# Attention denominators as extra columns of the value operand, divided out in rows of queries, in a three-stage decoder kernel

**Profiler page.** The page is one execution under the profiler, slowest core; times in us unless marked ns, Lnnn a source line. Parts: engine busy times, 40 slices in busy tenths (PEclk is TensorE's granted clock), DMA queues, the critical chain, the costliest instruction groups (busy, mean ns, idle before and its releaser), DMA issues.

```text
span 734.2 us, 20169 instructions
## 1 busy us (share of the span) xinstructions
PE 636.4 (87%) x7760; PEld 519.2 (71%) x7761; DVE 437.5 (60%) x817; ACT 275.5 (38%) x322; POOL 217.0 (30%) x270
## 2 busy tenths in 40 slices
PE   5767999989899999875178999999999899999993
PEld 4554676757676767543167888889888889889892
DVE  7258478787878788856625543746446354643431
ACT  2327344444444444432023434424343252522220
POOL 5012214242524243534311122222223223222222
PEclk9989899999999999967579999999999999999998
DMA  8200010101015101001523341534325243111110
GB/s 288 84 1 30 2 35 18 56 19 47 25 56 188 37 9 37 24 23 44 158 80 77 110 122 29 154 77 136 88 32 185 36 136 90 29 27 32 29 27 8
DMA packets 32220, 49.29 MB, mean 67 GB/s; under 512 B 4304, under 2 KB 25680, under 8 KB 32176
## 3 DMA queue, kind: packets, MB, share of 16 engines
q1 hardware_dynamic: 20192, 31.87, 12.8%
q0 software_dynamic: 9232, 14.19, 9.5%
q10 hardware_dynamic: 2752, 2.63, 1.1%
HBM read 36.93 MB, written 12.67 MB: 68 GB/s over the span
## 4 chain that ended last, share of the span: by engine, by line
PE 69%; DVE 12%; issue 6%; ACT 6%; DMA 4%; POOL 2%; DVEq 1%; ACTq 0%; POOLq 0%
PE psum L996 24%; PE psum L1007 13%; PE psum L734 10%; PE psum L824 3%; PE psum L743 2%; PE psum L790 2%; DMA out_dram<-x,meta 2%; DVE rden L1190 2%; PE psum L725 2%; DVE wsplit L1239 2%; ACT wsplit L532 2%; PE psum L785 2%; PE psum L720 2%; PE psum L771 1%; PE psum L802 1%
## 5 line engine op out<-in xcount | busy, mean ns | idle before, releaser
L996 PE MATMUL psum<-v,wsplit 128*128 128x128 f16 x2496 | 145.5, 220 | 0.3 <-issue 0.2
L996 PEld LDWEIGHTS psum<-v,wsplit 128*128 128x128 f16 x2496 | 143.2, 99 | 1.5 <-issue 0.8
L1383 DVE TENSOR_TENSOR est<-psum,est 128x1024 f32<-128x1024 f32 x39 | 47.7, 1223 | 116.3 <-PE psum L996 116.1
L452 POOL DMA_INDIRECT out_dram<-x,meta x39 | 64.1, 1642 | 126.2 <-DVE x L1424 117.8
L1007 PE MATMUL psum<-wsplit,KS 128*128 128x256 f16 x624 | 72.5, 273 | 12.0 <-issue 8.2
L618 ACT ACTIVATE est<-psum 128x1024 f32<-128x1024 f32 x39 | 39.9, 1023 | 105.9 <-PE psum L996 105.9
L1007 PEld LDWEIGHTS psum<-wsplit,KS 128*128 128x128 f16 x624 | 58.9, 98 | 24.4 <-issue 17.9
L996 PE MATMUL psum<-xn,wsplit 128*128 128x128 f16 x1248 | 71.9, 219 | 1.8 <-issue 1.8
L996 PEld LDWEIGHTS psum<-xn,wsplit 128*128 128x128 f16 x1248 | 70.0, 98 | 4.5 <-issue 4.2
L1239 DVE SCALAR_TENSOR_TENSOR wsplit<-raw_w,wsplit 128x2048 f32 (+1 forms) x24 | 54.5, 2290 | 21.1 <-ACT wsplit L532 17.0
L446 POOL DMA_DIRECT2D xrec<-xs x41 | 23.6, 575 | 145.9 <-issue 142.2
(11 more groups left out here) (213 smaller groups left out, 1016.3 us busy)
## 6 DMA issues: line engine op xcount, KB each, us to landing
raw_w<-in_L_ffn_w_dram SPq DMA_DIRECT2D x24, 1024.0 KB, 5.4
xrec<-xs POOLq DMA_DIRECT2D x42, 130.0 KB, 2.4
cin<-in_ctx_dram SPq DMA_DIRECT2D x8, 256.0 KB, 2.8
xin<-in_x_dram SPq DMA_DIRECT2D x8, 256.0 KB, 3.1
out_dram<-x ACTq DMA_DIRECT2D x8, 256.0 KB, 2.2
out_dram<-x,meta POOLq DMA_INDIRECT x39, 3.8
xs<-padrec ACTq DMA_DIRECT2D x4, 130.0 KB, 3.1
xs<-padrec SPq DMA_DIRECT2D x4, 130.0 KB, 3.8
```

The source lines that it names most:

```text
L452: pool.indirect_dma_start(out=out_rows, out_offset=bass.IndirectOffsetOnAxis(ap=meta[k % UNROLL][:, 0:1].bitcast(U32), axis=0), in_=yw[k % ...
L996: last = nc.tensor.matmul(r[:, f * P:(f + 1) * P], w, rows_[:, kb, :], start=(kb == 0 and n == 0), stop=(kb == KB - 1 and n == 2))
L1383: V.tensor_tensor(h[:], ring[(2 * k + 1) % TURNS][:, :], su[:], ALU.mult).then_inc(S["h"], 1)
```

**Starting point.**

| | before |
|---|---|
| median of the timed runs | 740.06 us |
| profiled execution, its own time | 735.8 us |
| span in the profile | 734.2 us |
| PE busy | 636.4 us (87%) |
| PE weight loads busy | 519.2 us (71%) |
| VectorE busy | 437.5 us (60%) |
| ScalarE busy | 275.5 us (38%) |
| GpSimd busy | 217.0 us (30%) |
| chain that ended last | PE 69%, DVE 12%, issue 6%, ACT 6%, DMA 4% |

**Computes.**

```
x = x + retention(layernorm(x))
Q, K, V = heads(layernorm(x) @ wq.T), heads(ctx @ wk.T), heads(ctx @ wv.T)
Q, K = rotated(Q), rotated(K)
scores = einsum('bhqd,bhkd->bhqk', Q, K) / sqrt(16)
scores = where(causal, -inf, scores)
attn = softmax(scores, axis=-1)                      # the denominators: sums over k
x = x + einsum('bhqk,bhkd->bhqd', attn, V) @ wo_w.T + wo_b
logits = layernorm(x) @ gate_w                       # two of 8 experts for each row
for i in range(8):
    h = silu(xn @ w1[i]) * (xn @ w3[i])
    out = out + (h @ w2[i]) * weight_i
```

**Change tried.**

- The values and a block of ones become one operand of 32 columns for each head and block of keys (`vone`), so one matmul gives 16 sums of weighted values and 16 copies of the denominator, and `weighted_values` has half the matmuls.
- ScalarE copies the result out of PSUM (`pv0`, `pv1`). In the next call TensorE transposes it to rows of queries (`weighted_rows`, four transposes a group), VectorE takes the reciprocal of one column for each head and block and multiplies (`attention`, now of s3), TensorE transposes back (`attention_transposed`, four), ScalarE copies that out, and `proj` follows.
- The splits of expert 0's weights move from the second call into the first call and the start of the second; on VectorE `second_expert(0)` comes after the two calls of `attention`.
- In the expert phase TensorE keeps the table's number of a tile in a register from `up` to `down` and doesn't read it a second time.
- The load of experts from 2 on waits until the third tile of rows has been gathered.

```diff
 SECOND = [f"s{u}" for u in range(6)] + ["mT"] + [f"e{u}" for u in range(6)] + ["pv0", "pv1"]
-THIRD = ["proj", "x2nT", "gate", "pre"]
+THIRD = ["w0", "w1", "atT", "proj", "x2nT", "gate", "pre"]
...
-READ_OUT = {"ctxT": ["ctxT_sb"], "xnT": ["xnT_sb"], "k": ["k_read"], "vc": ["vpad"], "qT": ["qT_sb"],
+READ_OUT = {"ctxT": ["ctxT_sb"], "xnT": ["xnT_sb"], "k": ["k_read"], "vc": ["vone"], "qT": ["qT_sb"],
             "v": ["v_sb"], "aT": ["a_sb"], "kst0": ["kst0_sb"], "kst1": ["kst1_sb"], "oT": ["x1"], "x1nT": ["x1nT_sb"],
-            "q": ["q_read"], "qst0": ["qst0_sb"], "qst1": ["qst1_sb"], "mT": ["mT_sb"], "pv0": ["attn0"], "pv1": ["attn1"],
+            "q": ["q_read"], "qst0": ["qst0_sb"], "qst1": ["qst1_sb"], "mT": ["mT_sb"], "pv0": ["pv0_sb"], "pv1": ["pv1_sb"],
+            "w0": ["attn0"], "w1": ["attn1"], "atT": ["atT_sb"],
...
-        vpad = sb2("vpad", [P, TB * PAIRS, 2 * QUAD])
-        onepad = sb("onepad", [P, 2 * QUAD])
+        vone = sb2("vone", [P, TB * H, QUAD])
...
         est = [sb(f"est{i}", [P, 2 * BANK]) for i in range(2)]
-        rden, atT = sb("rden", [P, KB, T]), sb("atT", [P, KB, T])
+        pv = [sb(f"pv{g}_s", [P, 2 * T]) for g in range(2)]
+        rden, at_rows = sb("rden", [P, 2, TB * PAIRS]), sb("at_rows", [P, 2, TB, P])
+        atT = sb("atT", [P, KB, T])
...
-        def in_first_expert_body(s1, s2, s3):
-
-            return s1 and s2 and not s3
...
+
+            sp.wait_ge(loaded[2], 16)
...
                     link(nc.gpsimd.memset(rec[c][par][:, :, D + 2:REC], 0.0))
-            link(nc.gpsimd.memset(onepad[:], 0.0))
-            link(nc.gpsimd.memset(onepad[:].rearrange("p (u d) -> p u d", d=DK)[:, 0:4:3, :], 1.0))
...
             def body(s1, s2, s3, s0):
-                splits = in_first_expert_body(s1, s2, s3)
...
                     if isinstance(s1.b, int):
-                        act.wait_ge(S["vzero"], 2)
-                    nc.scalar.activation(vpad[s1.par][:].rearrange("p g (u d) -> p g u d", d=DK)[:, :, 0:4:3, :],
-                                         place("vc", s1.par).rearrange("p (g i d) -> p g i d", i=2, d=DK), ACT.Copy).then_inc(S["vpad"], 1)
+                        act.wait_ge(S["vones"], 2)
+                    nc.scalar.activation(vone[s1.par][:, :, 0:DK], place("vc", s1.par).rearrange("p (h d) -> p h d", d=DK),
+                                         ACT.Copy).then_inc(S["vone"], 1)
                     copy_out("xnT", s1, flat(xnT[s1.par][:]), KB * T, "xnT_sb")
+                if s3:
+                    copy_out("atT", s3, flat(atT[:]), KB * T, "atT_sb")
+                if s1:
...
                     round_turned(s1, "k")
-                    if splits:
-                        first_expert(0)
                     copy_out("qT", s1, flat(qT[s1.par][:]), KB * T, "qT_sb")
-                    if splits:
-                        first_expert(1)
...
                     copy_pairs(s1, "kst1", KS)
-                    if splits:
-                        first_expert(2)
+                    if s1.first:
+                        first_expert(0)
+                        first_expert(1)
...
                     copy_out("x1nT", s1, flat(xnT[s1.par][:]), KB * T, "x1nT_sb")
+                    if s1.first:
+                        first_expert(2)
...
                     exp(s2, 5)
+                if s2:
+                    copy_out("pv0", s2, pv[0][:], 2 * T, "pv0_sb")
...
                     copy_pairs(s1, "qst1", QS)
+                if s2:
+                    copy_out("pv1", s2, pv[1][:], 2 * T, "pv1_sb")
...
-                pe.wait_ge(S["vpad"], bt.c)
+                pe.wait_ge(S["vone"], bt.c)
...
                     for kb in range(TB):
-                        for w, at in ((vpad[bt.par], 0), (onepad, T)):
-                            for quad in range(4):
-                                o, hd = QUAD * quad, 2 * quad + i
-                                e0 = (3 * g + hd // 4) * 2 * BANK + hd % 4 * T if kb == 0 else (3 * g + 2) * 2 * BANK + hd * P
-                                value = w[:, kb * PAIRS + 4 * g + quad, i * QUAD:(i + 1) * QUAD] if at == 0 else w[:, i * QUAD:(i + 1) * QUAD]
-                                last = nc.tensor.matmul(r[o:o + QUAD, at + kb * P:at + T], value, exps[:, e0:e0 + T - kb * P],
-                                                        start=(i == 0 and kb == 0 and at == 0), stop=(i == 1 and kb == 1),
-                                                        skip_group_check=True)
+                        for quad in range(4):
+                            o, hd = QUAD * quad, 4 * i + quad
+                            e0 = (3 * g + i) * 2 * BANK + quad * T if kb == 0 else (3 * g + 2) * 2 * BANK + hd * P
+                            last = nc.tensor.matmul(r[o:o + QUAD, i * T + kb * P:(i + 1) * T], vone[bt.par][:, kb * H + 8 * g + hd, :],
+                                                    exps[:, e0:e0 + T - kb * P], start=(i == 0 and kb == 0), stop=(kb == 1),
+                                                    skip_group_check=True)
...
+
+            def weighted_rows(bt, g):
+
+                pe.wait_ge(S[f"pv{g}_sb"], bt.c)
+                r = unit(f"w{g}", bt)
+                for j in range(TB):
+                    for i in range(2):
+                        last = nc.tensor.transpose(r[:, (2 * j + i) * P:(2 * j + i + 1) * P],
+                                                   pv[g][:, i * T + j * P:i * T + (j + 1) * P], ident[:])
+                last.then_inc(S[f"w{g}_ps"], 1)
+
+            def attention_transposed(bt):
+                for g in range(2):
+                    pe.wait_ge(S[f"attn{g}"], bt.c)
+                r = unit("atT", bt)
+                for g in range(2):
+                    for j in range(TB):
+                        last = nc.tensor.transpose(r[:, g * T + j * P:g * T + (j + 1) * P], at_rows[:, g, j, :], ident[:])
+                last.then_inc(S["atT_ps"], 1)
...
                     scores(s2, 0)
+                if s3:
+                    weighted_rows(s3, 0)
...
                     scores(s2, 1)
+                if s3:
+                    weighted_rows(s3, 1)
...
                     scores(s2, 2)
+                if s3:
+                    attention_transposed(s3)
...
                 if s3:
-                    pe.wait_ge(S["attn0"], s3.c)
-                    pe.wait_ge(S["attn1"], s3.c)
+                    pe.wait_ge(S["atT_sb"], s3.c)
...
+
+            held = [pe.alloc_register(f"held{i}") for i in range(PE_UNROLL)]
+
+            def take_expert(sl, k):
+
+                count = expert_count(sl)
+                pe.reg_mov(held[k % PE_UNROLL], count)
+                return count
...
                 if k < SLOTS - LAG:
-                    hidden_products(sl + LAG, k + LAG, expert_count(sl + LAG))
+                    hidden_products(sl + LAG, k + LAG, take_expert(sl + LAG, k + LAG))
...
-                count = expert_count(sl)
+                count = pe.snap(held[k % PE_UNROLL])
...
             pe.wait_ge(S["tab"], 1)
-            hidden_products(1, 1, expert_count(1))
+            take_expert(0, 0)
+            hidden_products(1, 1, take_expert(1, 1))
...
             for par in range(2):
-                V.memset(vpad[par][:], 0.0).then_inc(S["vzero"], 1)
+                V.memset(vone[par][:], 1.0).then_inc(S["vones"], 1)
...
-                dve.wait_ge(S[f"pv{g}_ps"], bt.c)
-                r = place(f"pv{g}", bt.par)
-                then(V.reciprocal(rden[:, g, :], r[:, T:2 * T]), f"rden{g}", bt.c)
-                V.tensor_tensor(atT[:, g, :], r[:, 0:T], rden[:, g, :], ALU.mult).then_inc(S[f"attn{g}"], 1)
+                dve.wait_ge(S[f"w{g}_ps"], bt.c)
+                r = place(f"w{g}", bt.par).rearrange("p (n u) -> p n u", u=QUAD)
+                then(V.reciprocal(rden[:, g, :], r[:, :, DK]), f"rden{g}", bt.c)
+                if not bt.first:
+                    dve.wait_ge(S["atT_ps"], bt.c - 1)
+                V.tensor_tensor(at_rows[:, g].rearrange("p j (h d) -> p (j h) d", d=DK), r[:, :, 0:DK],
+                                rden[:, g, :].unsqueeze(2).broadcast_to([P, TB * PAIRS, DK]), ALU.mult).then_inc(S[f"attn{g}"], 1)
...
             def body(s1, s2, s3, s0):
-                splits = in_first_expert_body(s1, s2, s3)
-                if not s1 and not s2:
-                    second_expert(0)
...
                     normalise("ln1", s1, xin[p1], ag[p1], rs[p1], [xn[p1]], "xn")
+                if s2 and s2.first:
+                    first_expert(1)
+                    first_expert(2)
...
                     maximum(s2, 0)
+                if s3:
+                    attention(s3, 0)
...
                     maximum(s2, 1)
+                if s3:
+                    attention(s3, 1)
+                if not s1 and not s2:
+                    second_expert(0)
...
                     statistics("ln3", s3, x2, st3, ag3)
-                if splits:
-                    first_expert(0)
...
```

(12 more changed lines are left out.)

**After the run.** The edit saved 3.0% of the run time.

The changed kernel takes 716.25 us, the median of 4 runs (713.43 to 719.29), against 738.92 us before (735.6 to 740.18, 4 runs on the same chip). The ratio is 0.970, 95% interval 0.965 to 0.975: 22.7 us less by the medians. Forecast were 718 us, between 706 and 731 us.

The account below looks back on a forecast made before the run. TensorE was taken to bound each call's first half and nearly all the expert phase, with VectorE racing it at a call's end. Terms of -5, -2, -4, -3 and -8 us sum to -22 us: 718 us, range 706 to 731 us.

Parts of the forecast that it names:

- The attention in the calls: Pipeline calls: halved weighted values and a smaller reciprocal outweigh three added groups of transposes, about -5 us over the calls.
- strongest counter-case: Every call's first half: transposes wait on VectorE and ScalarE, +32 us in eight calls; down gaps stay; near 752 us.
- -2 us for the drain: Drain of the pipeline: two reciprocals stood before the last projection; -2 us more from the new attention.
- The splits of expert 0: Second call: 2.20 us of VectorE and 1.80 us of ScalarE leave its path for idle time, -4 us.
- The last scatter: End of the pipeline: with expert 2's loads held back the scatter falls from 7.65 to about 4.5 us, -3 us.
- The register: Expert phase, before down products: a kept register replaces the table read, part of TensorE's idle issue time, -8 us.

Follow-up runs that it names:

- light weight loads: Changed kernel loading only an eighth of each weight matrix for experts 2 to 7: 710.13 us; with the table also read twice, 721.22 us.

**Why the prediction came out right in size, and which of its steps missed.**

**The main cause.** The change saves 22.7 us by the medians (738.92 to 716.25 us), and in the profiled executions, whose spans differ by 16.5 us, all of it lies in the pipeline ahead of the experts. The largest single piece there is the move of the splits of expert 0's weights: the second call of the pipeline fell from 42.0 to 33.5 us, and with the splits alone put back it took 40.6 us and the whole kernel 725.81 us, 0.988 of the kernel before on the same chip, against 0.970 with the whole change. The new attention is next, 4 to 6 us: with the old attention alone put back the five full calls took 184.5 us against 179.2 to 181.8 us in the executions with the new one, and the kernel 0.980 of before. The kept register is worth as much as the splits by its ratio (0.987 with the table read a second time), and 11.1 us where weight loads are light (710.13 against 721.22 us), but in the profile gathers that come late and slower first tiles take it back: the expert phases of before and after are 361.1 and 362.7 us. The profiled execution after was the slowest of four, so at the median the expert phase may be some us shorter. The ratios of the kernels with one part undone don't add up to the whole (0.9, 1.7, 1.7 and, for the wait that holds the weight loads back, 1.4% against 3.0%), each being known to about half a per cent, and two of the parts meeting in the same late gathers.

**The attention in the calls.** Forecast were 1.4 us from halving the weighted values, a reciprocal down from 1.68 to about 0.2 us, 1.95 us more for transposes, and -5 us in all over the calls. Measured: 2.84 to 1.51 us for the values, 1.757 to 0.248 us for the reciprocal, 0.44 + 0.44 + 0.53 us for the transposes, 0.9 us less in each of five full calls (-4.4 us; 1.8 to 2.8 us by other executions with the new attention), and 0.7 us in the second. This step held, in kind more surely than in size. The forecast's strongest counter-case had the transposes waiting on VectorE and ScalarE in turn in every call, some 2 us each. In the full calls TensorE did not wait there: the transposes stand directly between scores and projections. In the drain, the last two calls, it did, 1.9 and 1.4 us for VectorE and 0.8 us for ScalarE. The forecast of -2 us for the drain left these waits out: they are 4.1 us, the waits for the old division were 4.6 us, and the old attention put back cost the drain 0.5 us.

**The splits of expert 0.** Forecast were -4 us, the 2.20 us on VectorE and 1.80 us on ScalarE that the chain of waits showed; measured, 7.1 us of the second call. This term was mis-sized. As waits the two pieces cost 2.9 us, since a part of them ran beside other work: up to the third of its six groups of shifted scores (scores with their maxima taken off) the call took 24.0 us with the splits and 21.1 us without. The step that failed is taking these waits for the whole cost. The other 4.2 us are TensorE's clock. Behind the waits, in which TensorE was busy for 3.28 of 6.30 us and last idle for 3.03 us, the granted clock of the next 10.40 us was 0.52, near the lower level (1.2 of 2.4 GHz), and the work from that third group to the end of the `q` rows (the projection of the queries) took 9.5 us instead of 5.3 us at 1.00. With the splits put back alone both numbers were there again, 24.0 and 9.5 us, the clock at 0.50. A look at the granted clock of that call before the change would have shown it. The Trainium skill, "TensorE: Matmul & The Clock Gate", section "Part 1: The HAM clock gate (the "warmup" mystery)", says that the throttled state is the default and that activity releases it; the trace agrees, with 0.52 behind the waits and 1.00 where they are gone.

**The last scatter.** Forecast was a fall from 7.65 us to about 4.5 us, -3 us, by holding back the weight loads of the later experts; it fell to 3.28 us, and without the hold it took 7.28 us. The step was right as far as it went, but it took the hold to be free. From the first to the tenth tile's `up` products the changed kernel takes 82.3 us, without the hold 78.6 us. Of these 3.7 us, 1.8 us stand at a late gather between the eighth and the ninth, which with an eighth of the load traffic is gone, and 1.4 us in the first tile, whose cause stays open.

**The register.** Forecast were -8 us from the gaps before the down products. The gaps did close, 18.1 to 8.3 us of idle time, and from the tenth to the last `up` the changed kernel is 7.6 us shorter than itself with the table read a second time (253.1 against 260.7 us). So the term was near in size. What the step missed is that closed gaps need not come off the end: with light weight loads the same register gains 13.0 us in that stretch, and the expert phase as a whole did not get shorter. The difference of 5.4 us is close to the late gathers': in that stretch TensorE waits 5.6 us for rows in the changed kernel, 1.3 us with the table read a second time, and not at all with light loads. The mechanism is a chain on GpSimd, scatter-add of a tile's rows to the output, its landing, then the next gather, with less slack in a shorter tile step. Where a scatter-add begins just after VectorE has begun to split weights, it takes GpSimd 2.5 to 3.7 us instead of 1.6 us, and the split's end lets the next weight load go, beside which it lands after 7.1 to 8.3 us instead of 3.8 us. With an eighth of the load traffic the long instructions are still there, the landings take 4.9 to 5.9 us, and the waits are gone. So that the loads are needed for the late gathers is shown by a run; that the split holds GpSimd back is read from rows, without a run that moves it. That more weight traffic slows the scatter-add agrees with the Trainium skill, "DMA: Bandwidth & Descriptors", section "Issuing engines are not separate DMA queues", which has all issuing engines share the same 16 DMA engines. That the shared engines are what stretches this part of the landing is not separated here from other ways in which the loads could do it.

The total of -22 us is thus close to the measured -22.7 us partly by luck: the splits were worth 3.1 us more than forecast, the drain and the hold less, and of the register's gain the profile shows nothing in the length of the expert phase. How much of it the median keeps is not settled: with the table read a second time the kernel took 0.987 of before against 0.970, which would be some 12 us, and the profiled executions show 4.6 us (spans of 722.3 and 717.7 us).

**What to carry to other kernels.**

Look at the granted clock behind every wait that a change removes: the lower clock cost more here (4.2 us) than the waits ahead of it (2.9 us). Before counting closed gaps of the bounding engine as gain, find the next chain that its step paces, here scatter-add, landing and gather, and compare its length at its slowest (8.3 us), not its median (3.8 us), with the step to be reached. Dividing after a transpose pays when one reciprocal for each head and row replaces one for each element (0.248 against 1.757 us), and the transposes (1.41 us for twelve) cost less than the halved products save (1.33 us in each of two groups).

**What the runs showed of the hardware that was not expected.**

- A second read of a one-word table by TensorE, between a tile's two short transposes and its `down` products, cost 0.45 us a tile (257.4 against 244.4 us over 29 tiles), though the same read ahead of the `up` products shows almost no gap (2.0 us of issue over the 39 tiles before the change).
- An indirect scatter-add of 128 rows takes GpSimd 1.6 us and lands in 3.8 us. When it began 0.1 us or more after VectorE had begun a 2.29 us split of weights, it ended 1.5 us after that split's end (2.5 to 3.7 us, five times after the change); when it began ahead of the split, as each time with light loads and the table read twice, it took 1.6 us. Beside a load of 1 MB such late starters landed in 7.1 to 8.3 us, with an eighth of the load in 4.9 to 5.9 us.
- A stretch in which TensorE was busy 3.28 of 6.30 us, the last idle piece 3.03 us, was followed by 10.40 us at a granted clock of 0.52; behind one with 3.07 of 4.30 us, the last idle piece 1.23 us, the clock stayed at 1.00.
